# Retention inside a three-part decoder layer: one gate projection two heads' slots earlier, rotated q in its own buffer, sine products in PSUM

## What was changed

The first half of the gate's projection for the next batch goes from slot 14 to slot 10, and the second half from slot 15 to slot 14; to suit, the output projection writes its two halves into the PB banks in the other order, and the waits that guard the banks follow. Rotated q gets a buffer of one batch in place of a share of the gate's buffer, and the wait of its rotation for the gating of the batch before goes. The rotation multiplies the PSUM bank by the sines in place, in one pass, with the sign and the order of the sines in the table, and adds the neighbours from PSUM in two passes of half the width. TensorE turns the widened roots ahead of slot nine's heads instead of behind them, and VectorE normalises in slot nine instead of ten. The second sum of the output's parts moves behind the low parts of x in slot two. Some small tiles share space, and the roots are taken in place. `sel` keeps one block of ones at a shifting place.

```diff
-        rot = sb("rot", [P, D])
-        q_rot = gate[:].rearrange("p b c t -> p b (c t)").rearrange("p b (k d) -> p b k d", k=TT)
+        q_rot = sb("q_rot", [P, TT, D])
...
-        K_SLOTS, Q_SLOTS, V_SLOTS, U_SLOTS, GATE_SLOTS = (0, 2), (3, 5), (6, 8), (12, 13), (14, 15)
+        K_SLOTS, Q_SLOTS, V_SLOTS, U_SLOTS, GATE_SLOTS = (0, 2), (3, 5), (6, 8), (12, 13), (10, 14)
...
-                pool.tensor_tensor(root[:], veps[:], everywhere(power), ALU.pow).then_inc(s_root, 1)
+                pool.tensor_tensor(veps[:], veps[:], everywhere(power), ALU.pow).then_inc(s_root, 1)
...
-                    if prev and t == 0:
-                        dve.wait_ge(s_gated, 2 * n - 2)
-                turned = k_rot[:, t] if g < 2 else q_rot[:, par, t]
-                out, src, part = pairs(turned), pairs(PB[t]), pairs(rot)
-                dve.tensor_tensor(out, src, table(0, 2), ALU.mult)
-                if g or prev:
-                    dve.wait_ge(s_rot, 4 * n + g)
-                dve.tensor_tensor(part[:, :, :, 0], src[:, :, :, 1], table(1, 1), ALU.mult)
-                dve.tensor_tensor(part[:, :, :, 1], src[:, :, :, 0], table(2, 1), ALU.mult).then_inc(s_rp, 1)
+                turned = k_rot[:, t] if g < 2 else q_rot[:, t]
+                out, src = pairs(turned), pairs(PB[t])
+                dve.tensor_tensor(out, src, cosines, ALU.mult)
+                dve.tensor_tensor(heads(PB[t]), heads(PB[t]), sines, ALU.mult).then_inc(s_rp, 1)
                 if between is not None:
                     between()
                 dve.wait_ge(s_rp, 4 * n + g + 1)
-                dve.tensor_tensor(turned, turned, rot[:], ALU.add).then_inc(s_rot, 1)
+                dve.tensor_tensor(out[:, :, :, 0], src[:, :, :, 1], out[:, :, :, 0], ALU.add)
+                dve.tensor_tensor(out[:, :, :, 1], src[:, :, :, 0], out[:, :, :, 1], ALU.add).then_inc(s_rot, 1)
...
-                dve.tensor_tensor(y, PB[t][:], y, ALU.add).then_inc(s_res, 1)
+                dve.tensor_tensor(y, PB[1 - t][:], y, ALU.add).then_inc(s_res, 1)
...
-                    if prev and s == 10:
+                    if prev and s == 9:
                         normalise(*before(hj, par), 0)
                         normalise(*before(hj, par), 1)
...
-                    if prev and s in (0, 2):
-                        out_sum(*before(hj, par), s // 2)
+                    if prev and s == 0:
+                        out_sum(*before(hj, par), 0)
...
+                        if s == 2:
+                            out_sum(*b, 1)
...
-                project(t, oT_hi, oT_lo, WO, s_u)
+                project(t, oT_hi, oT_lo, WO, s_u, 1 - t)
...
+                    if prev and s == 9:
+                        turn_rstd(*before(hj, par))
                     if (prev or s >= 2) and (here or s < 2):
...
                             pe.wait_ge(s_gate, 2 * i + t + 1)
+                            if t == 0 and prev:
+                                pe.wait_ge(s_res, 2 * i - 2)
                             project(t, ct_hi, ct_lo, WK, s_k)
...
-                        if s == 9:
-                            turn_rstd(*b)
                         if s in U_SLOTS:
                             t = U_SLOTS.index(s)
-                            if proj:
+                            if proj and t == 0:
                                 pe.wait_ge(s_vlo, 2 * n + 2)
-                            elif here:
-                                pe.wait_ge(s_gate, 2 * i + t + 1)
+                            elif proj:
+                                pe.wait_ge(s_gate, 2 * n + 1)
...
                     if proj and s in GATE_SLOTS:
                         k = GATE_SLOTS.index(s)
-                        if prev:
-                            pe.wait_ge(s_res, 2 * i - 1 + k)
+                        if k == 0:
+                            pe.wait_ge(s_vlo, 2 * n + 1)
+                        elif prev:
+                            pe.wait_ge(s_res, 2 * i - 1)
                         else:
                             pe.wait_ge(s_vlo, 2 * n + 2)
                         project_gate(k)
```

More of the change, by code:

```diff
@@ L689, in retention @@
         dtab = sb("dtab", [P, 2, TT, HEADS])
-        sel = sb("sel", [P, C, HEADS])
+        sel = sb("sel", [P, 2 * HEADS - HC])
         gcol = sb("gcol", [P, C])
@@ L700, in retention @@
         k_rot = sb("k_rot", [P, TT, D])
-        rot = sb("rot", [P, D])
-        w_mean = sb("w_mean", [P, C * HEADS])
         qkT_hi = sb("qkT_hi", [P, 2, C, T], F32R)
@@ L711, in retention @@
         low = sb("low", [P, C, T])
+        w_mean = low[:, 0, 0:C * HEADS]
         gate = sb("gate", [P, 2, C, T])
-        q_rot = gate[:].rearrange("p b c t -> p b (c t)").rearrange("p b (k d) -> p b k d", k=TT)
+        q_rot = sb("q_rot", [P, TT, D])
         sT_hi = sb("sT_hi", [P, 2, 3 * P], F32R)
@@ L721, in retention @@
         veps = sb("veps", [P, TT, HEADS])
-        root = sb("root", [P, TT, HEADS])
         rstd = rsq[:].rearrange("p c t -> p (c t)").rearrange("p (t d) -> p t d", t=TT)
@@ L725, in retention @@
         mv = sb("mv", [P, 2, 2])
[L726 to L730, removed]
+        small = sb("small", [P, 8])
+        lnv, lnr = (small[:, 2 * k:2 * k + 2].rearrange("p (t o) -> p t o", o=1) for k in range(2))
+        power, eps, one = (small[:, k:k + 1] for k in (4, 5, 6))
         SB = [bank(f"scores{k}") for k in range(2)]
@@ L806, in _ @@
             sp.dma_start(xa, tokens(x1, 0, 0)).then_inc(s_xa, 16)
-            for dst, src in ((idf, ident), (qtab, q_tab), (ktab, k_tab), (mtab, mask_tab), (dtab, decay_tab), (sel, head_sel),
-                             (gcol, g_b), (obias, out_b.partition_broadcast(P))):
-                sp.dma_start(dst[:], src).then_inc(s_const, 16)
+            for dst, src in ((idf[:], ident), (qtab[:], q_tab), (ktab[:], k_tab), (mtab[:], mask_tab), (dtab[:], decay_tab), (sel[:], head_sel),
+                             (gcol[:], g_b), (obias[:], out_b.partition_broadcast(P))):
+                sp.dma_start(dst, src).then_inc(s_const, 16)
             for k in (WQ, WG, WO):
@@ L1032, in rotate @@
                 t = g % 2
-                def table(k, copies):
-                    tab = (ktab if g < 2 else qtab)[:, t, k].unsqueeze(1).broadcast_to([P, HEADS, S // 2])
-                    return tab.unsqueeze(3).broadcast_to([P, HEADS, S // 2, 2]) if copies == 2 else tab
+                tab = ktab if g < 2 else qtab
+                cosines = tab[:, t, 0].unsqueeze(1).broadcast_to([P, HEADS, S // 2]).unsqueeze(3).broadcast_to([P, HEADS, S // 2, 2])
+                sines = tab[:, t, 1:3].rearrange("p k s -> p (k s)").unsqueeze(1).broadcast_to([P, HEADS, S])
                 def pairs(ap):
@@ L1093, in widen_rstd @@
                 dve.tensor_copy(rstd.rearrange("p t (h s) -> p t h s", h=HEADS),
-                                root[:].unsqueeze(3).broadcast_to([P, TT, HEADS, S])).then_inc(s_rstd, 1)
+                                veps[:].unsqueeze(3).broadcast_to([P, TT, HEADS, S])).then_inc(s_rstd, 1)
             def var_eps(hj, par):
@@ L1174, in weight_lo @@
                     groups = raw.rearrange("p (a s) -> p a s", s=S)
-                    dve.tensor_reduce(w_mean[:], groups, AX.X, ALU.add).then_inc(s_wmean, 1)
+                    dve.tensor_reduce(w_mean, groups, AX.X, ALU.add).then_inc(s_wmean, 1)
                     dve.wait_ge(s_wmean, 1)
-                    dve.tensor_scalar(w_mean[:], w_mean[:], 1.0 / S, None, ALU.mult).then_inc(s_wmean, 1)
+                    dve.tensor_scalar(w_mean, w_mean, 1.0 / S, None, ALU.mult).then_inc(s_wmean, 1)
                     dve.wait_ge(s_wmean, 2)
-                    dve.tensor_tensor(groups, groups, w_mean[:].unsqueeze(2).broadcast_to([P, C * HEADS, S]),
+                    dve.tensor_tensor(groups, groups, w_mean.unsqueeze(2).broadcast_to([P, C * HEADS, S]),
                                       ALU.subtract).then_inc(s_wc, 1)
@@ L1212, in w_parts, with project @@
                 return [(w_hi[:, k, c], w_lo[:, k, c]) for c in range(C)]
-            def project(t, hi, lo, w, done):
-                split_product(pe, PB[t][:], parts(hi, lo, t), w_parts(w)).then_inc(done, 1)
+            def project(t, hi, lo, w, done, bank=None):
+                split_product(pe, PB[t if bank is None else bank][:], parts(hi, lo, t), w_parts(w)).then_inc(done, 1)
             def project_gate(k):
@@ L1236, in turn_qk @@
                 pe.wait_ge(s_rot, 4 * (2 * hj + par) + 4)
-                for n, turned in enumerate((q_rot[:, par, 0], q_rot[:, par, 1], k_rot[:, 0], k_rot[:, 1])):
+                for n, turned in enumerate((q_rot[:, 0], q_rot[:, 1], k_rot[:, 0], k_rot[:, 1])):
                     last = pe.transpose(VB[c % 2][:, n * P:(n + 1) * P], turned[:, c * P:(c + 1) * P], idf[:])
@@ L1265, in variances @@
                     for c in range(C):
-                        last = pe.matmul(VB[0][:, t * HEADS:(t + 1) * HEADS], rsq[:, c, t * P:(t + 1) * P], sel[:, c],
```

(22 more changed lines are left out.)

## What the kernel has to compute

```python
def _xpos(x, downscale):        # sin_s, cos_s: tables of position and feature
    x1, x2 = (x[..., ::2], x[..., 1::2])
    rot = jnp.stack((-x2, x1), axis=-1).reshape(x.shape)
    return x * cos_s + rot * sin_s
...
q = jnp.einsum('bld,hde->bhle', query, W_Q)      # 16 heads of 32
k = jnp.einsum('bld,hde->bhle', key, W_K)        # key and value: the context
v = jnp.einsum('bld,hde->bhle', value, W_V)
q = _xpos(q, downscale=False)
k = _xpos(k, downscale=True)
sim = jnp.einsum('bhnd,bhsd->bhns', q, k) * _decay_mask(L, H)[None]
ret = jnp.einsum('bhns,bhsd->bhnd', sim, v)
mu = ret.mean(axis=-1, keepdims=True)
var = ret.var(axis=-1, keepdims=True)
ret = (ret - mu) / jnp.sqrt(var + GN_EPS)
ret = ret.transpose(0, 2, 1, 3).reshape(B, L, D)
gate = jax.nn.silu(query @ g_w.T + g_b)
return ret * gate @ out_w.T + out_b
...
x = _layernorm(x + _L0_xattn_ref(x, ctx_1024, ctx_1024, ...), axis=-1)
```

## Baseline

| | |
|---|---|
| median of 3 runs | 4334.66 us (4334.17 to 4335.65) |
| profiled execution, its own time | 4337.44 us, span 4335.6 us |
| PE, DVE, ACT, POOL busy (share of the span) | 92%, 71%, 63%, 49% |
| retention | about 1600 to 3320 us of the span |
| one batch of it, 2377.90 to 2431.20 | PE 49.96, DVE 41.94, ACT 30.31, POOL 26.41 us busy; PEclk 1.00 |
| rotation of one token tile of q on DVE (L1049, L1052, L1053, L1057), mean of one | 686, 415, 415, 697 ns |
| DVE idle before L1049 of q, for POOL L871, in all 32 batches | 19.7 us |
| POOL L857, the last low part of the next context, in the batch of the rows below | from 2445.44 us, 0.74 us |

### Its profile

One profiled execution on the slowest core, in us unless ns is written; L12 is line 12 of the kernel. 1 busy time (PEld: TensorE's weight loads), 2 busy tenths in 40 slices (PEclk: granted clock), 3 DMA queues, 4 the chain that ended last, 5 costly groups with the idle time before them and its releaser, 6 DMA issues. The chain is left out here.

```text
span 4335.6 us, 84574 instructions
## 1 busy us (share of the span) xinstructions
PE 3992.6 (92%) x26560; PEld 3505.3 (81%) x26560; DVE 3063.5 (71%) x7042; ACT 2710.5 (63%) x7408; POOL 2133.6 (49%) x2271
## 2 busy tenths in 40 slices
PE   5999999999999986999999999999959999999998
PEld 4888888888888875888888888888848888888887
DVE  5888888888888886777777777777744444444444
ACT  4777777777777773555555555555536666666665
POOL 5555655555555542445445445455434444444443
PEclk9999999999999997999999999999969999999999
DMA  3443334433344433444454454444421111111110
GB/s 105 99 104 87 87 88 104 107 92 87 87 97 105 103 83 115 100 127 110 104 132 108 104 131 104 114 120 104 123 86 33 38 39 44 36 36 36 41 44 32
DMA packets 156248, 379.25 MB, mean 87 GB/s; under 512 B 32212, under 2 KB 36948, under 8 KB 154388
## 3 DMA queue, kind: packets, MB, share of 16 engines
q1 hardware_dynamic: 156196, 378.60, 33.8%
HBM read 126.82 MB, written 50.86 MB: 41 GB/s over the span
## 5 line engine op out<-in xcount | busy, mean ns | idle before, releaser
L1635 DVE TENSOR_TENSOR e_diff<-e_recon_bank,e_xT 128x512 f32<-128x512 f32 x512 | 331.5, 687 | 594.7 <-PE e_recon_bank L47 585.9
L1587 ACT ACTIVATE e_diff<-e_diff,e_dcol 128x256 f32<-128x256 f32 x1024 | 508.6, 498 | 220.1 <-DVE e_diff L1635 220.0
L960 ACT ACTIVATE r_sT_hi<-r_scores 128x384 fp32r<-128x384 f32 x512 | 251.8, 492 | 514.3 <-DVE r_scores L1074 512.6
L373 ACT ACTIVATE a_prob<-a_scores,a_nmax 128x256 f32<-128x256 f32 x512 | 241.5, 472 | 291.9 <-DVE a_nmax L435 291.8
L442 DVE TENSOR_SCALAR a_prob<-a_prob,a_rden 128x256 f32<-128x256 f32 (+1 forms) x1024 | 393.6, 426 | 18.1
L45 PE MATMUL a_proj<-a_w_hi,a_xt_hi 128*128 128x512 f32 x768 | 321.9, 419 | 74.7 <-DVE a_w_lo L524 33.0
L307 POOL TENSOR_TENSOR a_rstd<-a_var,a_power 128x16 f32<-128x16 f32 x128 | 372.9, 2914 | 10.0
L1074 DVE TENSOR_TENSOR r_scores<-r_scores,r_mtab 128x256 f32<-128x256 f32 x512 | 218.4, 427 | 205.3 <-PE r_scores L1246 202.5
L1550 POOL TENSOR_TENSOR e_h_hi<-e_h,e_ones 128x256 fp32r<-128x256 f32 x256 | 158.8, 620 | 415.7 <-ACT e_h L1580 415.7
L1083 DVE TENSOR_TENSOR r_sT_lo<-r_scores,r_sT_hi 128x384 fp32r<-128x384 f32 x512 | 281.6, 550 | 109.4 <-ACT r_sT_hi L960 109.3
L45 PE MATMUL e_recon_bank<-e_h_hi,e_dec_hi 128*128 128x256 f32 x1024 | 294.3, 287 | 35.4 <-POOL e_h_lo L1552 35.4
(11 more groups left out here) (219 smaller groups left out, 14607.9 us busy)
## 6 DMA issues: line engine op xcount, KB each, us to landing
a_stack<-a_qkT_hi SPq DMA_DIRECT2D x512, 128.0 KB, 2.5
r_stack<-r_qkT_hi SPq DMA_DIRECT2D x512, 128.0 KB, 2.4
r_xbuf<-x SPq DMA_DIRECT2D x65, 512.0 KB, 5.1
a_stack<-a_qkT_lo SPq DMA_DIRECT2D x256, 128.0 KB, 2.5
r_stack<-r_qkT_lo SPq DMA_DIRECT2D x256, 128.0 KB, 2.4
a_xt_raw<-xT SPq DMA_DIRECT2D x33, 512.0 KB, 6.0
r_ct_raw<-ctxT SPq DMA_DIRECT2D x33, 512.0 KB, 4.9
a_xtok<-x SPq DMA_DIRECT2D x32, 512.0 KB, 7.2
```

The costliest lines, as they stand in the source:

```text
L373: act.activation(prob[:, slot, 0:2 * P], SB[slot % 2][:, 0:2 * P], ACT.Exp, bias=nmax[:, slot, 1:2], accum_out=den[:, slot, 1:2])
L960: act.activation(sT_hi[:, k], SB[k][:, 0:3 * P], ACT.Copy).then_inc(s_shi, 1)
L1587: last = act.activation(diff[:, k, c * T:(c + 1) * T], diff[:, k, c * T:(c + 1) * T], ACT.Square, bias=dcol[:, at:at + 1], accum_out=sq[:, ...
L1635: dve.tensor_tensor(diff[:, k], RB[k][:], xT[:, par, 2 * k:2 * k + 2].rearrange("p c t -> p (c t)"), ALU.subtract).then_inc(s_diff, 1)
```

## Timing with the edit

Change in run time: +0.23%.

| | before | changed |
|---|---|---|
| median | 4335.78 us (11 runs, 4334.17 to 4338.31) | 4345.60 us (11 runs, 4340.49 to 4351.10) |
| ratio to before | | 1.0023, 95% interval 1.0013 to 1.0032 |
| profiled execution: span, mean granted clock | 4335.6 us, 0.982 | 4339.7 us, 0.976 |

The kernel became slower by 0.23%; 4308 us was forecast, and 4345.6 us lies outside the range of 4280 to 4336 us.

What follows compares the result with a forecast made beforehand. TensorE was taken to bound the retention stage, so only its idle gaps could be won: 4334.7 - 59 for gaps + 36 for a new stack wait = 4312, taken as 4308 us; range 4280 to 4336 us.

Steps and rivals of the forecast that it cites:

- 59 us of gaps closed: TensorE's recurring gaps in the loop's 30 batches: waits for normalisation, low score parts and low part of x nearly all close.
- 4 us more because the stack seemed to come a little sooner: End of batch: the queue's traffic seems to stop a little before 2446.4, so 4308 us is taken instead of 4312.
- the later sum for the low part of x: The later sum for x should close TensorE's 9.0 us of waits for the low part of x.
- the new wait for the stack: Next batch's first scores, wanted earlier, wait for the stack's last transfer: 1.2 us a batch, 36 us in 30 batches.
- The other gaps: TensorE's 35.3 us of transposes awaiting normalisation and about 15 of 32.9 us of head values awaiting low score parts close.
- The rotation: On VectorE: four passes become two of 512 and two of 256 columns, about 2.2 us either way.
- VectorE's wait of 19.7 us for GpSimd: The q rotation's wait for GpSimd, removed by its own buffer, was said to delay VectorE alone; no size given.
- The strongest way to the other side: VectorE delivers the stack's source another 2 us late: new wait 3.2 us a batch against 2 us won, 4370 us.

## Review

### Why the prediction was wrong

The forecast was 27 us faster: 59 us of gaps closed, 36 us of a new wait paid, and 4 us more because the stack seemed to come a little sooner. The kernel became 10 us slower. Two steps failed. The main one is TensorE's clock, for which the sum had no term at all: its falls cost 22 us in the execution that was traced. The second is the later sum for the low part of x, which was counted as 9 us won and won nothing.

- **The clock.** The change puts an idle gap of 0.43 us right ahead of the variances, sixteen matmuls of 16 columns. In 14 of the loop's 29 batch lengths the granted clock then fell from 1.00 to 0.50 for about 3.4 us, and each such batch took 46.8 us instead of 45.25: 14 x 1.55 is 22 us. Putting back one thing, the sum of the output's parts ahead of the low parts of x, took the falls away, and the kernel took 4323.3 us instead of 4345.6. Making that one move alone in the kernel before brought falls in 26 of the 29 and 4390.8 us against 4340.5 in the same session. And with the sum left late but ScalarE taking the second squares ahead of its two row copies, so that they were ready 0.6 us before they were wanted, there was no fall, and the kernel took 4306.7 us. So it is the gap in this place that drops the clock, and neither the narrow matmuls alone nor the new wait for the stack of about 1.2 us. (With the gate's second half in slot fifteen, one longer stop for the stack, 1.92 us, had a fall behind it.) The kernel before has gaps of up to 1.27 us in slot ten without any fall, so a gap's length alone doesn't tell. The Trainium skill, TensorE: Matmul & The Clock Gate, section "A second HAM failure mode: psum-queue depth-cycling", says that frequent short idles between groups of matmuls can make the clock swing between its two levels. These traces agree in that gaps of 0.43 us (changed kernel) and 0.46 us (sum alone moved) were enough; but the kernel before has short idles in every batch as well (1.27, 0.50 and 0.30 us) and no fall, so how often they come doesn't decide it here.

- **The step that failed inside the sum: the later sum for x.** The prediction counted the 9.0 us that TensorE waited for the low part of x as won. That wait did go, and the same work then waited one slot later. The heads of slot two and the projection of slot three on TensorE, and the second squares on ScalarE, before:

```profile
2452.54 0.36 PE L1254 MATMUL r_out<-r_sT_hi,r_v_pack 128*65 128x256 f32 x1
...
2457.10 0.49 PE L45 MATMUL r_proj<-r_w_hi,r_xT_hi 128*128 128x512 f32 x1 [0.30 <-DVE r_xT_lo L1067]
...
2459.87 0.61 ACT L972 ACTIVATE r_rsq<-r_ret 128x512 f32<-128x512 f32 x1
```

and changed:

```profile
2362.05 0.36 PE L1247 MATMUL r_out<-r_sT_hi,r_v_pack 128*65 128x256 f32 x1
...
2366.14 0.45 PE L45 MATMUL r_proj<-r_w_hi,r_xT_hi 128*128 128x512 f32 x1
...
2369.42 0.61 ACT L968 ACTIVATE r_rsq<-r_ret 128x512 f32<-128x512 f32 x1
```

Counted from slot two's heads, the projection began after 4.56 us before and after 4.09 us changed; but ScalarE began the second squares after 7.33 us before and after 7.37 us changed. VectorE has both the low parts of x and the sum to do in slot two, in either order, and the mask of slot three stands behind both; ScalarE's high part, its two row copies and then the squares follow on the mask. TensorE came 0.47 us sooner to a point that had not moved. The 9.0 us before the projection became 13.1 us before the variances, where the falls begin. Where the clock stays at 1.00, the two orders give the same batch: 45.25 us in an undisturbed batch of the changed kernel (one without a fall) and 45.2 us with the sum put back; 45.9 us with the sum alone moved and 45.88 us before.

- **The other gaps: right.** The wait for the normalisation, 35.3 us, is gone, and the wait of the head values fell from 32.9 to 9.7 us, 23 us where 15 were counted; 17 of the 23 are in the loop. The earlier roots alone don't do this: with the sum put back and the gate back in slots fourteen and fifteen, but the roots still turned early, the wait for the normalisation was gone, and the head values waited 72.9 us in its place. A batch without a fall took 46.56 us, more than the 45.88 us of the kernel before, and the kernel took 4395.2 us with its falls. So the gate half in slot ten is what closes the gaps. That run kept the new rotation too, and no run separates the rotation from the earlier roots.

- **The new wait for the stack: right.** It was forecast at 1.2 us a batch and 36 us in all. It measured 40.5 us in 32 stops, 1.23 us a batch in the loop, so the 4 us that were taken off for an earlier stack did not come. The last transfer of the stack and the scores that wait for it, in the changed kernel:

```profile
2355.01 0.60 SPq L795 DMA_DIRECT2D r_stack<-r_qkT_hi  x1
...
2357.48 0.39 PE L1238 MATMUL r_scores<-r_stack 96*128 96x256 f32 x1 [1.29 <-DMA r_stack<-r_qkT_hi]
```

The transfer is issued 3.38 us behind the start of slot fourteen (3.28 before), and TensorE reaches the next batch's scores one gate half, 2.86 us, earlier. With both halves back behind the last transposes the wait was 0.9 us. Putting the remaining half in slot fifteen instead of fourteen changed nothing (37.2 us, 4347.6 us), as the work in between is the same.

- **The rotation: right in its cost.** Sine products in place in PSUM and two additions of half width cost VectorE what the four passes had cost (0.68, 0.69, 0.42 and 0.41 us changed). The buffer of its own for rotated q took away VectorE's wait of 19.7 us for GpSimd. That this wait delayed VectorE alone was argued; no run took it away by itself.

- **The strongest way to the other side** was named as a stack 2 us later still (4370 us). The outcome lay on that side, but the stack came when it was forecast; the direction came from a cause that was not on the list.

Put together, for the profiled executions: an undisturbed batch went from 45.88 to 45.25 us, 0.63 x 29 = 18 us won; 14 falls cost 22 us; that makes +3 us in the loop, where the first and the thirtieth mark lie 1330.37 us apart before and 1333.82 us changed, and +4.1 us over the whole span. The medians differ by 9.8 us: the executions of the changed kernel spread over 10.6 us and those of before over 4.1, and the profiled one is near the lower end. More falls in the others would explain it. Their mean granted clocks point that way (0.977 in the fastest, 0.974 in the slowest), but they don't order all the runs, and only one execution was traced, so this stays open.

The waits don't explain all of the 0.63 us. TensorE's idle time in a batch went from 2.06 to 1.66 us, and its busy time, with the clock up, from 43.82 to 43.58 us with the same 288 matmuls. With the squares ready early these were 1.23 and 43.41 us. There the idle time is 24 us less over the loop, close to the 23 us of the forecast's sum (59 less 36), and the busy time another 12 us less, which the sum didn't have and whose cause was not looked for.

### What to carry to other kernels

When a wait on the bounding engine is closed by reordering another engine, follow that other engine's chain to the next thing the bounding engine needs: if the chain has the same work in it, the wait only moves. Where it moves to can matter more than its size: 0.4 us of idle ahead of a run of very narrow matmuls cost another 1.5 to 1.9 us through the clock in each batch in which it fell, and making their input ready 0.6 us early won 39 us, some 18 of them from the shorter batch and the rest mostly from the falls that went. After any reordering look at the granted clock in stretches of a few microseconds and at the lengths of single batches: the page's clock in tenths showed almost nothing, and the list of waits showed less idle than before for a slower kernel.

### What the runs showed of the hardware

In the loop a fall of the granted clock to 0.50 lasted about 3.4 us and cost 1.7 us of TensorE's time each time; five falls in one kernel lasted twice as long. It needed no long idle: 0.42 to 0.47 us followed by sixteen matmuls of 16 columns (1.93 us) were enough in some batches, and the fall began 1.6 to 3.2 us after the gap had ended. In another kernel two gaps of 0.77 and 1.64 us, four transposes ahead of each, went with a fall in 20 batches. It hit alternate batches in one kernel (14 of 29) and nearly all in another (26 of 29) with the same gap before the same matmuls, so the same place can be passed with and without a fall.
